# Scan products turned at once, exponential two rows sooner, scales 7 and 8 reordered, norm guard on ScalarE

**Profiler page.** One profiled execution on the slowest core, in us unless ns is written; L12 is line 12 of the kernel. 1 busy time (PEld: TensorE's weight loads), 2 busy tenths in 40 slices (PEclk: granted clock), 3 DMA queues, 4 the chain that ended last, 5 costly groups with the idle time before them and its releaser, 6 DMA issues.

```text
span 962.5 us, 38905 instructions
## 1 busy us (share of the span) xinstructions
PE 704.2 (73%) x16816; PEld 537.5 (56%) x16816; DVE 824.1 (86%) x1630; ACT 448.2 (47%) x613; POOL 408.8 (42%) x581
## 2 busy tenths in 40 slices
PE   2159868886887777877877787876787688636488
PEld 2146656665656655655656565665565566514456
DVE  5759797899989997999989988999798998998622
ACT  2174645545463528263644536353835465520232
POOL 3000353374328444455427432744444543743800
PEclk9678997999689879998989968997989989955689
DMA  6013201310112102110221011210211011010001
GB/s 198 6 63 94 96 1 49 96 48 6 44 57 72 30 3 96 50 47 7 62 69 60 10 37 62 72 30 3 96 49 48 7 47 46 5 31 3 4 3 44
DMA packets 19112, 44.52 MB, mean 46 GB/s; under 512 B 3072, under 2 KB 9360, under 8 KB 18800
## 3 DMA queue, kind: packets, MB, share of 16 engines
q1 hardware_dynamic: 18928, 41.82, 14.0%
HBM read 39.13 MB, written 2.49 MB: 43 GB/s over the span
## 4 chain that ended last, share of the span: by engine, by line
PE 33%; DVE 25%; issue 20%; ACT 12%; POOL 4%; ACTq 0%; DVEq 0%; POOLq 0%; DMA 0%
PE ps L443 14%; DVE ZS L1170 8%; PE ps L543 7%; DVE rec_t L1166 5%; DVE ps L1195 4%; PE ps L459 4%; ACT pd L775 3%; ACT pi L784 2%; DVE AB L1195 2%; POOL C L1001 2%; PE ps L745 1%; PE ps L520 1%; DVE E L1236 1%; ACT AB L777 1%; PE ps L734 1%
## 5 line engine op out<-in xcount | busy, mean ns | idle before, releaser
L443 PE MATMUL ps<-V,w_ring 128*128 128x256 f32 x1024 | 280.2, 427 | 41.5 <-ACT raw L829 16.5
L443 PEld LDWEIGHTS ps<-V,w_ring 128*128 128x128 f32 x1024 | 208.5, 212 | 92.7 <-issue 41.6
L819 ACT ACTIVATE sq<-ps 128x512 f32<-128x512 f32 x128 | 76.3, 597 | 178.7 <-PE ps L443 178.4
L1170 DVE TENSOR_TENSOR ZS<-ZS,rec_t 128x128 f32<-128x128 f32 x512 | 152.9, 339 | 0.1
L1166 DVE TENSOR_TENSOR rec_t<-AB,ZS 128x128 f32<-128x128 f32 x512 | 152.4, 339 | 0.3
L543 PE MATMUL ps<-C,raw 32*32 32x32 f32 x8192 | 99.1, 206 | 49.7 <-issue 34.5
L543 PEld LDWEIGHTS ps<-C,raw 32*32 32x32 f32 x8192 | 89.7, 118 | 68.0 <-issue 67.6
L1038 POOL TENSOR_TENSOR st_all<-hist,kin 128x128 f32<-128x128 f32 x64 | 59.2, 925 | 130.2 <-ACT kin L874 125.8
L1001 POOL TENSOR_TENSOR C<-AB,raw 128x1024 f32<-128x1024 f32 x32 | 75.5, 2386 | 88.4 <-DVE AB L1195 88.4
L1195 DVE TENSOR_TENSOR ps<-raw,ps 128x1024 f32<-128x1024 f32 x64 | 78.1, 1220 | 14.4 <-PE ps L479 14.4
L459 PE MATMUL ps<-sq,band 128*32 128x256 f32 x512 | 72.8, 408 | 19.6 <-ACT sq L819 19.6
(11 more groups left out here) (158 smaller groups left out, 1285.9 us busy)
## 6 DMA issues: line engine op xcount, KB each, us to landing
w_ring<-in_w_bc SPq DMA_DIRECT2D x64, 512.0 KB, 3.6
x_scratch<-raw SPq DMA_DIRECT2D x1, 1024.0 KB, 3.9
xt<-in_x SPq DMA_DIRECT2D x8, 128.0 KB, 2.1
out_y<-C SPq DMA_DIRECT2D x4, 256.0 KB, 2.3
x<-x_scratch SPq DMA_DIRECT2D x7, 128.0 KB, 3.1
coef<-in_sel SPq DMA_DIRECT2D x1, 512.0 KB, 5.0
w_conv<-in_conv_w SPq DMA_DIRECT2D x1, 512.0 KB, 4.6
w_ring<-in_w SPq DMA_DIRECT2D x2, 256.0 KB, 3.0
```

Of the source, the lines that this page charges most:

```text
L443: mm = pe.matmul(ps[:, 6 + u % 2, TB * i:TB * i + TB], weights[:, half, P * g4:P * g4 + P], V[:, half, :], start=(half == 0), stop=(half = ...
L819: act.activation(sq[:, u % 3, :], ps[:, 6 + u % 2, :], ACT.Square).then_inc(sq_ready, 1)
L1170: dve.tensor_tensor(two_ways(ZS, *new, r), two_ways(ZS, *old, r), rec_t[:, gh], op).then_inc(rec_a, 1)
```

**Starting point.**

| what | value |
|---|---|
| median of 3 runs | 969.27 us (965.34 to 971.75) |
| profiled execution | 964.25 us, span 962.5 us |
| VectorE (DVE) busy | 824.1 us, 86% |
| TensorE (PE) busy, matmuls | 704.2 us, 73% |
| ScalarE (ACT) busy | 448.2 us, 47% |
| GpSimd (POOL) busy | 408.8 us, 42% |
| granted TensorE clock, mean | 0.86 |
| chain that ended last | PE 33%, DVE 25%, issue 20%, ACT 12%, POOL 4% |
| DVE waiting for the exponential (L784), in total | 36.0 us in 8 waits |
| DVE waiting for scores (L543), in total | 18.4 us in 9 waits |
| DVE waiting for scales (L479), in total | 14.4 us in 10 waits |
| guard addition on DVE (L1185) | 14.7 us in 16 instructions |

**Computes.**

```python
proj = einsum('btd,od->bto', layernorm(x), W_in)          # gate, value_raw, params
value = silu(causal_conv4(value_raw))                      # 256 channels = 32 heads x 8
dt = clip(softplus(params[..., 0] + dt_bias), 1e-4, 0.1)   # per token and head
kd = 0.5 * sigmoid(params[..., 1]);  A = exp(A_log)        # 32 heads x 32 states
bc = einsum('bti,oi->bto', value, W_bc).reshape(B, T, 32, 4, 32)
bc = bc / (sqrt(sum(bc * bc, axis=-1, keepdims=True)) + 1e-8)
Bz, Bx, Cz, Cx = bc[..., 0, :], bc[..., 1, :], bc[..., 2, :], bc[..., 3, :]
# for each token t, with states z, s of 32 heads x 32 x 8:
S = 1 / (1 + dt * kd + dt * dt * A)
z = S * (z - dt * A * s + dt * Bz * u)
s = s + dt * z + dt * Bx * u
y = Cz . z + Cx . s
out = ((y + skip * value) * silu(gate)) @ W_out.T
```

**Modification.** On ScalarE `products_turned` keeps the turn alone, ahead of row 2 of the next block; the logarithm becomes a function of its own behind that row, and the exponential stands behind row 4 in place of row 5. On VectorE the product with the inverse moves ahead of the last raw row, so the exponential waits for count 11 in place of 12 and the fifth scale (`FREE[4]`) for 12 in place of 11. On TensorE the scales with index 6 and 7 each stand directly behind scores, ahead of a product. The guard 1e-8 is added by ScalarE behind the root. ScalarE's `split_scales` for the first half goes ahead of `own_values`. In the first block alone, VectorE in place of GpSimd splits the first scales.

```diff
-        FREE = (None, None, 4, 7, 11, 14, EH + 4, EH + 7)
+        FREE = (None, None, 4, 7, 12, 14, EH + 4, EH + 7)
...
                 scores(b, 0, 1)
+                scale(b, 6)
                 if after:
                     product(b + 1, 0, 2)
                     sums(b + 1, 0, 0)
-                scale(b, 6)
                 scores(b, 0, 2)
+                scale(b, 7)
                 if after:
                     product(b + 1, 0, 3)
-                scale(b, 7)
                 scores(b, 0, 3)
...
                 act.activation(pd[:, :, :], d_rows_of.rearrange("p a l -> p l a"), ACT.Copy).then_inc(pd_turned, 1)
+
+            def logarithms(b):
                 act.wait_ge(pd_turned, b + 1)
                 act.activation(d_rows_of, d_rows_of, ACT.Ln).then_inc(ln_ready, 1)
...
-                    act.wait_ge(ec, EC * b - EH + 12)
+                    act.wait_ge(ec, EC * b - EH + 11)
...
                 act.activation(rt[0:64, :], ps[0:64, 4, 0:TB], ACT.Sqrt).then_inc(root, 1)
+                act.wait_ge(root, 2 * b + part + 1)
+                act.activation(rt[0:64, :], rt[0:64, :], ACT.Identity, bias=guard[0:64, :]).then_inc(rt_step, 1)
...
+                split_scales(b, 0)
                 own_values(b)
-                split_scales(b, 0)
                 roots(b, 1)
...
                     copy_out(b + 1, 0, 1)
-                    rows_out(b + 1, 0, 2, 3)
...
                 products_turned(b)
-                rows_out(b, 0, 3, 6)
+                rows_out(b, 0, 2, 3)
+                logarithms(b)
+                rows_out(b, 0, 3, 5)
                 inverse_products(b)
-                rows_out(b, 0, 6, 8)
+                rows_out(b, 0, 5, 8)
                 roots(b, 0)
...
+            pool.memset(guard[:, :], NORM_EPS).then_inc(zeroed, 1)
...
             def operand_sums(b):
-                split_scales(b, 0)
+                if not isinstance(b, int) or b:
+                    split_scales(b, 0)
...
             def row_scales(b, part):
 
-                dve.wait_ge(root, 2 * b + part + 1)
                 n, own = RT * b + 2 * part, rt[0:64, :]
-                dve.tensor_scalar(own, own, NORM_EPS, None, ALU.add).then_inc(rt_step, 1)
                 dve.wait_ge(rt_step, n + 1)
                 dve.reciprocal(own, own).then_inc(rt_step, 1)
+
+            def split_first():
+
+                own = rt[0:64, :]
+                dve.wait_ge(rt_step, 2)
+                dve.tensor_copy(rt_hi[0:64, :], own).then_inc(split, 1)
+                dve.wait_ge(split, 1)
+                dve.tensor_tensor(own, own, rt_hi[0:64, :], ALU.subtract).then_inc(split, 1)
+                dve.wait_ge(split, 2)
+                dve.tensor_copy(rt_mid[0:64, :], own).then_inc(split, 1)
+                dve.wait_ge(split, 3)
+                for k in range(2):
+                    rows = slice(NH * k, NH * k + NH)
+                    dve.tensor_tensor(rt3[2 * NH:3 * NH, 0, k, :], rt[rows, :], rt_mid[rows, :],
+                                      ALU.subtract).then_inc(split, 1)
...
+                step(B, B, steps(pi, gh, 1))
                 step(over_time(raw[:, 2, gh]), A, steps(S[:, 1], gh, 1))
                 after_scale()
-                step(B, B, steps(pi, gh, 1))
-                dve.wait_ge(ec, n + 12)
+                dve.wait_ge(ec, n + 11)
...
-                hooks = {2: lambda b: row_scales(b, 0), 5: turn_values} if before else {13: lambda b: row_scales(b, 0), 14: turn_values}
+                hooks = {2: lambda b: row_scales(b, 0), 5: turn_values} if before else {11: lambda b: row_scales(b, 0), 12: lambda b: split_first(), 13: turn_values}
```

More of the change, by code:

```diff
@@ L81, in mixer_kernel @@
         one = sb("one", [P, 1])
+        guard = sb("guard", [P, 1])
         junk = sb("junk", [P, 1])
@@ L693, in outer_products @@
                 mm.then_inc(outer, 1)
-            pe.wait_ge(zeroed, 14)
+            pe.wait_ge(zeroed, 15)
             pe.wait_ge(w_loaded, 16 * NREST)
@@ L948, in _ @@
                 act.activation(xT4[:, 512 * k:512 * k + 512], ps[:, k, :], ACT.Copy).then_inc(pro_act, 1)
-            act.wait_ge(zeroed, 14)
+            act.wait_ge(zeroed, 15)
             d_copy(0, 1)
@@ L954, in _ @@
             products_turned(0)
+            logarithms(0)
             inverse_products(0)
@@ L1089, in _ @@
             pool.tensor_copy(halo[:, 1:, :, 0], ends[:, 0:NB - 1, :, CH - 1]).then_inc(zeroed, 1)
-            pool.wait_ge(zeroed, 14)
+            pool.wait_ge(zeroed, 15)
             pool.wait_ge(pro_act, PRO_ACT)
             def operand_sums(b):
-                split_scales(b, 0)
+                if not isinstance(b, int) or b:
+                    split_scales(b, 0)
                 links(b)
@@ L1333, in _ @@
                 link(dve.tensor_tensor(lo, xres[0:NH, cols], mid, ALU.subtract))
-            dve.wait_ge(zeroed, 14)
+            dve.wait_ge(zeroed, 15)
             dve.sem_inc(x1_ready, 1)
```

**Estimate beforehand.** VectorE was taken to set the pace, TensorE close behind. Gains of 6 (transitions), 12 (guard), 2.5 (first block) and some 2 us (small waits) summed to 23 us, giving 946 us, range 935 to 959.

**Effect.** Faster: a run takes 1.5% less time than it did.

The changed kernel takes 954.16 us (median of 4 runs, 949.01 to 960.15). The kernel before, run beside it, takes 969.46 us, so the ratio is 0.9853, with a 95% interval from 0.9819 to 0.9887. The profiled execution takes 949.01 us and spans 947.2 us, 15.3 us less than before.

What follows compares the result with a forecast made beforehand.

Steps and rivals of the forecast that it cites:

- 1.55 us a block, 12 us in all: Guard off VectorE's path in the operand stage: 8 times 1.55, about 12 us; another 0.28 us in the recursion is hidden.
- the exponential about 3.5 us sooner: ScalarE after the scan: turn right behind the scan's end, row 5 behind the exponential; most of VectorE's 4.46 us wait goes.
- a longer wait at the mask: Eight steps into the next block's recursion: VectorE, already waiting 0.88 us for TensorE's scores, loses most of the 3.5 us there.
- TensorE starts the next block 0.9 us sooner: Block transitions: TensorE, held by products, row sums and row 5, gains only 0.9 us in each of seven, about 6 us.
- its own way to a slower kernel: Scales ahead of products and row 5 behind the exponential delay TensorE 3 us a block; about 980 us; slower chance 0.04.
- the 5.71 us: ScalarE after the scan: claimed to wait this long for a row of scores from TensorE before turning the products.
- The first block was to give 2.5 us: First block: splitting scales ahead of the own values takes some 2.5 us from the 5.28 us wait for first scales.
- The 2 us from small waits: Small waits, place not given: some 2 us more; earlier scales 7 and 8 were said mainly to feed slack.
- The exponential's 6 us: Seven block transitions: the sooner exponential was to yield 0.9 us in each, about 6 us.

**Why the prediction was right in direction and short in the sum.**

**The main cause of the gain is the guard.** The change made the kernel faster, 969.46 to 954.16 us. With the guard's addition alone moved from VectorE to ScalarE, the kernel before took 953.75 us (ratio 0.9867, interval 0.9804 to 0.993); with the guard alone put back on VectorE, the changed kernel took 962.08 us (0.9941, 0.9919 to 0.9963). So it is worth 8.5 to 12.9 us, the larger part of the change. The forecast gave it 1.55 us a block, 12 us in all. The stretch it stands in shortened by 1.72 us a block when the guard moved alone, and grew by 0.82 us when it was put back; the intervals of the times do not tell 8.5 from 12.9 us. The gain does not need a higher granted TensorE clock: its mean rose from 0.860 to 0.890 in the profiles of the whole change, but was 0.861 in the profile with the guard moved alone, and the times of the two are about the same.

The addition was dear for its place, not its size. In the recursion it took 0.28 us; in the operand stage it took 1.55 us, from 440.63 to 442.18, beside a GpSimd subtraction of two SBUF tiles (439.67 to 442.04):

```profile
439.67 2.37 POOL L990 TENSOR_TENSOR raw<-AB,E 128x1024 f32<-128x1024 f32 x1 [3.94 <-DVE AB L1195]
```

It ended 0.14 us behind that subtraction. All eight additions of the operand stages took 1.54 to 1.56 us, each begun beside such a subtraction and ended 0.14 or 0.15 us behind it; the eight in the recursion took 0.28 to 0.31 us with GpSimd idle for all or nearly all of that time. By the Trainium skill (SBUF — State Buffer, Who interferes with whom) `tensor_scalar` can run in a mode with two ports, which takes the pair that VectorE shares with GpSimd under an exclusive lock; whichever of the two issues first keeps it for its whole instruction, and the other waits. The durations in this trace agree; no run took the subtraction away. On ScalarE the addition takes 0.51 us, and VectorE's reciprocals wait 0.0 us for it in total.

**The direction and the range held.** The forecast was 946 us, 935 to 959. It had the exponential about 3.5 us sooner, and 3.15 us were measured; and it saw that a sooner exponential would turn into a longer wait at the mask, where VectorE needs the last scores from TensorE. The wait for scores grew from 18.4 to 35.4 us.

**The step that failed: TensorE starts the next block 0.9 us sooner.** This was to give 0.9 us in each of seven transitions from one block to the next, about 6 us. In the five transitions in which TensorE's loop branches back, its first product came 28.14 us after the end of VectorE's scan in place of 26.70 (means), 1.4 us later, and VectorE's mask of the last scores 53.21 us after that end in place of 52.52, 0.69 us later. (One of the five before took 54.64 us, with the granted clock at its lower level for 13.7 us of it.) In the two without that branch, into the loop and out of it, the mask came 2.26 and 1.24 us sooner. So the exponential's 3.15 us were worth 0.06 us in seven transitions together. Two causes are shown in the traces:

- Row 5, one of the rows of `bc` that ScalarE squares and copies out, moved behind the exponential, and TensorE's row sums, last product, spread of the steps and last sums follow row 5. TensorE's loop ended 1.55 us behind the exponential before, and 4.3 to 6.0 us after; the sooner exponential only paid for that. The forecast named row 5 as a hold on TensorE but gave it too little; row 5 behind the exponential was part of its own way to a slower kernel, at 3 us a block. With row 5 alone put back ahead of the exponential, the loop's end is 1.55 us behind it again, the mask comes at 51.61 us (mean of seven, in place of 52.39) and the time is 946.3 us (ratio 0.9799, 0.9732 to 0.9866, which overlaps that of the change), though the exponential is about 3 us later.
- The branch back at the end of TensorE's loop took 4.87 us in place of 3.59. The late last product released the last load of weights late, and it was in flight while TensorE fetched the loop's first instructions. With that load held until behind the first product the branch took 3.47 us. The whole kernel then took 951.2 us (0.9835, 0.9793 to 0.9876), not clearly less than the 954.16 us of the change, so what the branch alone is worth stays open.

By the Trainium skill (Runtime: NRT & Kernel Launch, Instruction fetch mechanics) a taken branch to a target outside the instruction window stalls until a DMA has fetched that page, in blocks of 16 KiB. The traces agree: while each of these branches lasts, one 16,384-byte transfer of the instruction queue begins, 0.9 to 1.5 us after the branch's start before the change and 2.4 to 2.6 us after it with the change, when weights were moving. That it queues behind the weights is inferred from the run with that load held, where it began 0.95 to 1.04 us after the branch's start.

The turn right behind the scan may still be worth its place. With row 5 ahead of the exponential in both, the kernel took 957.48 us (0.9879, 0.9841 to 0.9917) with row 2 ahead of the turn and 946.3 us (0.9799) with the turn first: 7.8 us by the ratios, though the intervals overlap a little, and the mask came 1.6 us sooner behind the scan. What held the turn before was the place of that row, and less the wait than the forecast read: the 5.71 us were spent on a row of `bc`, not of scores, and only 1.22 us of them lay behind the scan's end.

**The smaller terms.** The first block was to give 2.5 us, from splitting the first scales ahead of the own values; its wait for the first scales fell from 5.28 to 0.94 us, but the next two scales then had VectorE wait 1.81 and 1.61 us where it had not, and at the second block's scan 2.10 us were left. One addition of the guard stands in this stretch too: the guard moved alone gave 1.17 us of it, and with the guard put back 1.59 us of it stayed, so that 0.9 to 1.6 us are left for the split. The 2 us from small waits did not come: the waits for scales fell from 14.4 to 5.4 us in total, but with the two scales put back behind their products the kernel took 952.48 us (0.9864, 0.9824 to 0.9903), the same. With ScalarE's old order around the scan put back, row 5 with it, the kernel took the 957.48 us named above, 2.5 us more by the ratios with overlapping intervals, where 3 us in each of seven blocks would have been 21.

The forecast sum was 23 us and 15.3 us came. The exponential's 6 us and the 2 us of small waits are about the gap, but the single edits do not add up exactly: the guard measured 8.5 us in one kernel and 12.9 us in the other.

**What to carry to other kernels.**

Before an operation is pulled ahead on an engine, list what it jumps over and who waits for that: here one copied row of TensorE's chain went behind an exponential that takes 5 us with its table load, and the engine that had waited for the exponential waited for TensorE instead. A short VectorE instruction that takes several times longer in one place than in another is worth moving off; here the rows of GpSimd beside it suggested why. At a loop's end, look for the branch among the sequencer's records and for transfers in flight beside it.

**What was not expected of the hardware.**

The branch at the end of TensorE's loop takes 3.3 to 3.9 us in a quiet moment and 4.7 to 5.1 us beside a load of weights, over all runs; those of VectorE, ScalarE and GpSimd take 0.04 to 0.06 us in the same loop. In the profile it shows only as idle time put down to "issue". Also, the recursion's pairs of small VectorE products take 0.48 us alone and mostly 0.6 to 0.95 us while GpSimd runs the chunk states (read in the kernel before, 402 to 411 us), which the forecast did not price.
